# A product between the two halves of the sums, and other waits for the first gathers, in a two-layer graph network

### What does this kernel compute?

```python
def _ngcf_conv(x, W1, W2, src, dst, n_nodes):
    deg_out = jnp.clip(segment_sum(ones, src), 1.0)
    deg_in = jnp.clip(segment_sum(ones, dst), 1.0)
    norm = rsqrt(deg_out[src] * deg_in[dst])
    h_src, h_dst = x[src], x[dst]
    msg = (h_src @ W1 + h_src * h_dst @ W2) * norm[:, None]
    return x @ W1 + segment_sum(msg, dst)

h = relu(_ngcf_conv(x, W1_1, W2_1, edge_src, edge_dst, n))
h = _ngcf_conv(h, W1_2, W2_2, edge_src, edge_dst, n)
return _layernorm(x + h)
```

### What does the change do?

In each step of the two layers TensorE now sums the first four chunks of the batch, then does the product of two steps before, then sums the other chunks; before, the product came first. GpSimd's wait for sums is written in another form, with the same value as before in most batches. In layer one, batches 6 and 7, which waited for nothing, now wait after four, eight and twelve gathers until 10, 13 and 16 degree lookups are done. In layer two batch 2 waits for the first and second sum, where it waited for none, and batches 3 to 7 wait for one sum more than before.

```diff
--- before.py
+++ after.py
@@ -624,6 +624,7 @@
 RINGS = (8, 3)
 BANKS = 3
 HALF_BATCH = 4
+SOONER = ({}, {2: 2, 3: 1, 4: 1, 5: 1, 6: 1, 7: 1})
 
 
 COUNT_STEPS = [(0, 3), (0, 1, 2, 3, 4)]
@@ -844,8 +845,10 @@
             for b in range((BEGUN, 0)[l], BATCHES):
                 for i in range(BATCH[b]):
                     c = FIRST[b] + i
+                    if l == 0 and b < RING and i % HALF_BATCH == 0 and c > FIRST[BEGUN]:
+                        pool.wait_ge(k.degree_met, 8 * AHEAD + (2, 5, 8)[(c - FIRST[BEGUN]) // HALF_BATCH - 1])
                     if i % HALF_BATCH == 0:
-                        done(pool, summed, sums_of(b - RING) - 1 + i // HALF_BATCH)
+                        done(pool, summed, 2 * (b - RING) + 1 + i // HALF_BATCH + SOONER[l].get(b, 0))
                     nc.gpsimd.indirect_dma_start(out=rows[:, b % RING, i], out_offset=None, in_=tables[l],
                                                  in_offset=bass.IndirectOffsetOnAxis(ap=k.row_i[:, c:c + 1], axis=0)).then_inc(gathered[b % RING], 16)
 
@@ -867,10 +870,11 @@
 
                 pe.wait_ge(semaphore, first if turn is None else turn * more + first)
 
-            def add_up(b, turn=None):
-                until(sel_made, b + 1, turn, STEPS_A_ROUND)
-                until(split, b + 1, turn, STEPS_A_ROUND)
-                for i in range(BATCH[b]):
+            def add_up(b, turn=None, from_chunk=0, to_chunk=8):
+                if from_chunk == 0:
+                    until(sel_made, b + 1, turn, STEPS_A_ROUND)
+                    until(split, b + 1, turn, STEPS_A_ROUND)
+                for i in range(from_chunk, min(BATCH[b], to_chunk)):
                     c = FIRST[b] + i
                     for g in range(GROUPS):
                         if BEGINS[g] == c and g >= BANKS:
@@ -926,9 +930,10 @@
                         meet(LOOKUPS[s], i)
                 if s == 1 and l == 0:
                     pe.wait_ge(k.lanes_back, EARLY)
+                add_up(s, turn, 0, HALF_BATCH)
                 for g in ended(s - 2):
                     multiply(g, turn)
-                add_up(s, turn)
+                add_up(s, turn, HALF_BATCH, BATCH[s])
                 for g in ended(s - 1):
                     turn_over(g, turn)
                 if s in COUNT_AT[l]:
```

### Where does the old version spend its time?

One profiled execution on the slowest core, in us unless ns is written; L12 is line 12 of the kernel. 1 busy time (PEld: TensorE's weight loads), 2 busy tenths in 40 slices (PEclk: granted clock), 3 DMA queues, 4 the chain that ended last, 5 costly groups with the idle time before them and its releaser, 6 DMA issues. The chain is left out here.

```text
span 1120.2 us, 33831 instructions
## 1 busy us (share of the span) xinstructions
PE 814.0 (73%) x13162; PEld 748.6 (67%) x13162; DVE 976.5 (87%) x2390; ACT 742.0 (66%) x2763; POOL 807.6 (72%) x813
## 2 busy tenths in 40 slices
PE   0688568887888876877773677777777776777775
PEld 0587356777887876776672666676667666766675
DVE  8889888999999997777773569999999999998997
ACT  2312245988988997776771457776777677876774
POOL 8277775777777777777755777777777777777770
PEclk9999877898989989888886779998998999998997
DMA  9997211222222222222223244445444444444334
GB/s 207 193 294 282 59 34 49 70 69 70 79 66 70 79 68 68 69 69 55 68 68 93 52 83 88 89 96 116 95 85 89 93 96 86 91 91 95 84 76 67
DMA packets 148692, 105.09 MB, mean 94 GB/s; under 512 B 115768, under 2 KB 128760, under 8 KB 147836
## 3 DMA queue, kind: packets, MB, share of 16 engines
q1 hardware_dynamic: 123176, 71.17, 23.9%
q0 software_dynamic: 25216, 32.50, 15.9%
q10 hardware_dynamic: 212, 0.42, 0.1%
HBM read 58.92 MB, written 45.11 MB: 93 GB/s over the span
## 5 line engine op out<-in xcount | busy, mean ns | idle before, releaser
L849 POOL DMA_INDIRECT c_rows<-table,k_row_i x394 | 378.7, 961 | 136.6 <-issue 118.9
L849 POOL DMA_INDIRECT k_rows<-table,k_row_i x346 | 347.8, 1005 | 114.2 <-issue 103.9
L908 PE MATMUL c_out<-k_wcat,c_uvt 128*128 128x64 f32 x1516 | 206.6, 295 | 70.0 <-ACT c_uvt L990 67.8
L908 PEld LDWEIGHTS c_out<-k_wcat,c_uvt 128*128 128x128 f32 x1516 | 200.7, 211 | 84.2 <-ACT c_uvt L990 54.3
L981 ACT ACTIVATE c_sum<-c_sum,k_xh 128x64 f32<-128x64 f32 x762 | 163.8, 307 | 140.6 <-DVE c_sum L1200 139.7
L1141 DVE TENSOR_SCALAR c_sel<-k_place,k_grid 128x512 bf16<-128x512 f16 (+1 forms) x788 | 245.3, 380 | 0.0
L968 ACT ACTIVATE c_own<-k_xh 128x64 f32<-128x64 f32 x762 | 195.2, 387 | 0.0
L882 PE MATMUL c_sum<-c_rows,c_sel 128*128 128x64 bf16 x4701 | 165.7, 201 | 39.6 <-DVE c_rows L1151 37.8
L882 PEld LDWEIGHTS c_sum<-c_rows,c_sel 128*128 128x128 bf16 x4701 | 162.1, 103 | 43.8 <-issue 43.6
L882 PE MATMUL c_sum<-c_yr,c_sel 128*128 128x64 bf16 x1567 | 177.6, 206 | 2.8 <-DVE c_lo L1171 2.8
L882 PE MATMUL c_sum<-c_rest,c_sel 128*128 128x64 bf16 x1567 | 176.6, 207 | 0.0
(11 more groups left out here) (210 smaller groups left out, 1220.2 us busy)
## 6 DMA issues: line engine op xcount, KB each, us to landing
table<-c_y SPq DMA_DIRECT2D x47, 384.0 KB
out<-c_y SPq DMA_DIRECT2D x47, 256.0 KB, 2.6
c_res<-in_x SPq DMA_DIRECT2D x46, 256.0 KB
table<-k_xh SPq DMA_DIRECT2D x4, 1820.0 KB
c_rows<-table,k_row_i POOLq DMA_INDIRECT x394
k_rows<-table,k_row_i POOLq DMA_INDIRECT x346
table<-k_xh SPq DMA_DIRECT2D x1, 3575.0 KB
table<-k_xh SPq DMA_DIRECT2D x1, 1040.0 KB
```

The source lines that it names most:

```text
L849: nc.gpsimd.indirect_dma_start(out=rows[:, b % RING, i], out_offset=None, in_=tables[l], in_offset=bass.IndirectOffsetOnAxis(ap=k.row_i[:, ...
L908: last = nc.tensor.matmul(out_bank(g)[:, n, :], uvt[:, g % 2, n, :], weights, start=True, stop=True)
```

### How fast was the old version?

| what | value |
|---|---|
| time, median of three runs | 1128.49 us (1125.21 to 1129.66) |
| the profiled execution's own time | 1121.79 us |
| its span in the profile | 1120.2 us |
| busy, VectorE | 976.5 us (87%) |
| busy, TensorE matmul | 814.0 us (73%) |
| busy, GpSimd | 807.6 us (72%) |
| busy, ScalarE | 742.0 us (66%) |
| gathers L849 in layer one | 346, from 118.5 to 579.3 us |
| gathers L849 in layer two | 394, from 597.0 to 1094.5 us |
| mean granted TensorE clock | 0.899 of full speed |

### What was expected?

The gather queue on GpSimd was taken to bound both layers. It was to wait about 1.5 us more in all: 1128.5 + 1.5 = 1130.0 us, range 1123.0 to 1135.5, with no change the likeliest (0.67).

### Did it help?

Change in run time: +0.75%.

The changed kernel took 1135.17 us (median, 1130.23 to 1137.39) against 1126.11 us before (1122.24 to 1129.66): ratio 1.0075, 95% interval 1.0057 to 1.0094, so it is slower, by 9.06 us of the medians or under one per cent. The profiled execution took 1136.56 us (span 1134.9 us). The two profiled spans lie 14.7 us apart, more than the medians, since the one of before was a short execution (1121.79 us).

| stretch | before | after | difference |
|---|---|---|---|
| start to the first gather of layer one | 118.5 | 119.9 | +1.4 |
| gathers of layer one | 460.8 | 469.8 | +9.0 |
| last gather of layer one to the first of layer two | 17.8 | 20.9 | +3.1 |
| gathers of layer two | 497.5 | 499.1 | +1.6 |
| last gather to the end | 25.7 | 25.3 | -0.4 |

What follows compares the result with a forecast made beforehand.

Steps and rivals of the forecast that it cites:

- a lasting delay of the queue of gathers moves the end: Both layers: GpSimd's gather queue sets the length, so every lasting delay or gain of it moves the end.
- layer two would lose nothing: Layer two: later waits on batches 2 to 7 find their sums ready, the product has microseconds to spare; 0 expected.
- the pause of the first gathers: Layer one: the pause after four gathers, under 1 us, is absorbed by the queue's waits for sums.
- the sixth lookup would come free: Layer one, steps 2, 3 and 4: the product no longer holds up this lookup; gain estimated at 4 us in all.
- ScalarE's ReLU, waiting for the later product, would hold up the square root behind it: Layer one's lookup steps: the in-order root ends near 176, VectorE waits for it, some 3 us later a step.
- the queue's extra waits: Layer one: GpSimd's gather queue waits about 1.5 us more in all, giving 1130.0 us.
- lose some 3 us to the square root: Layer one's lookup steps: VectorE must wait for the root behind the ReLU, some 3 us later a step.
- The first halves: Layer one: they come 1 us sooner in step 3, about 2 us later in step 4, 3 us in step 5.
- The way to a real loss: Layer one: VectorE's whole lag, about 7 us by step 5, reaches the gather queue undiminished, 1135.5 us; slower given 0.18.
- a kernel in which ScalarE holds nobody up: Layer one: the favourable case, in which the 4 us from the lookups come back, 1124.5 us; faster given 0.15.

### Why was the prediction right in part of its mechanism and short in its size?

**The main cause.** The change is slower (ratio 1.0075) because in the five steps of layer one that look up degrees the product with the weights now lies between a step's last lookup and the next step's first. (Three of the five, steps 2 to 4, have a product.) With these five steps put back and all else changed, the kernel took 1127.47 us against 1126.33 us before (ratio 1.0014, 0.9987 to 1.0040); with these five alone changed it lost 0.52% (0.36% to 0.68%). In these steps TensorE and VectorE hand lookups to and fro, eight a step, and the pace of the step is theirs, not that of the gathers: before the change step 3 took 15.2 us (161.19 to 176.41), while eight gathers at 1.25 us need 10. The queue of gathers falls back in these steps and does not catch up. Its 93rd gather in layer one, behind them, starts as follows before the change, with it, with the square root moved ahead of the ReLU besides, and with the five steps put back:

```profile
247.50 0.94 POOL L849 DMA_INDIRECT k_rows<-table,k_row_i  x1 [0.30 <-issue]
255.31 0.95 POOL L852 DMA_INDIRECT k_rows<-table,k_row_i  x1 [0.30 <-issue]
251.12 1.43 POOL L852 DMA_INDIRECT k_rows<-table,k_row_i  x1 [0.30 <-issue]
247.00 0.94 POOL L852 DMA_INDIRECT k_rows<-table,k_row_i  x1 [0.30 <-issue]
```

The change puts the queue 7.8 us back here, and its last gather of layer one 10.4 us (589.66 against 579.25).

TensorE's timeline gives the balance of a step: the fifth, sixth and eighth lookup of step 3 and the first of step 4, before and then after.

```profile
165.56 0.48 PE L864 MATMUL k_p_count<-k_deg,c_hot_t 128*128 128x392 f16 x1 [0.82 <-DVE c_picks L1117]
...
169.80 0.52 PE L864 MATMUL k_p_count<-k_deg,c_hot_t 128*128 128x392 f16 x1
...
172.43 0.49 PE L864 MATMUL k_p_count<-k_deg,c_hot_t 128*128 128x392 f16 x1 [0.17 <-DVE c_picks L1117]
...
175.97 0.33 PE L864 MATMUL k_p_count<-k_deg,c_hot_t 128*128 128x392 f16 x1
```

```profile
169.39 0.49 PE L867 MATMUL k_p_count<-k_deg,c_hot_t 128*128 128x392 f16 x1 [0.82 <-DVE c_picks L1122]
...
171.45 0.49 PE L867 MATMUL k_p_count<-k_deg,c_hot_t 128*128 128x392 f16 x1 [0.94 <-DVE c_picks L1122]
...
174.05 0.48 PE L867 MATMUL k_p_count<-k_deg,c_hot_t 128*128 128x392 f16 x1 [0.17 <-DVE c_picks L1122]
...
182.05 0.33 PE L867 MATMUL k_p_count<-k_deg,c_hot_t 128*128 128x392 f16 x1
```

Between the fifth and the sixth lookup TensorE's time went from 4.24 us (165.56 to 169.80) to 2.06 us (169.39 to 171.45), and between the eighth and the next step's first from 3.54 us (172.43 to 175.97) to 8.00 us (174.05 to 182.05). A gain of 2.2 us stands against a loss of 4.5 us. In the first place VectorE had other work to do meanwhile (the own part added to the sums, the low-order part of the hidden rows, two pairs of selection matrices) and lost 2.00 us; in the second it has only two elementwise products and the norms left. What GpSimd's gathers then wait for is the lag of these steps: in layer one the waits for sums grew from 10.3 to 19.0 us.

**What held.** That a lasting delay of the queue of gathers moves the end: the 7.8 us were not made up for. That layer two would lose nothing: with the new order there alone the ratio was 1.0011 (0.9998 to 1.0024), nothing clear of noise. That the pause of the first gathers, 0.70 us, would vanish in later waits: with the new waits alone the kernel was not slower, 0.9975 (0.9955 to 0.9995). That the sixth lookup would come free: VectorE's wait for lookups fell from 8.6 to 3.9 us, 4.7 us against an estimate of 4. And that ScalarE's ReLU, waiting for the later product, would hold up the square root behind it: VectorE waits 13.6 us for it, where it had waited 0.3 us.

**The term that was mis-sized.** The forecast, 1130.0 us, put the queue's extra waits at 1.5 us and found no change the likeliest outcome; they grew by 8.7 us, and 1135.17 us was measured. Three numbers were too small. A step was to lose some 3 us to the square root; it lost 2.97, 5.17 and 5.18 us in steps 2, 3 and 4. The first halves (the sums of a batch's first four chunks) were to come 1 us sooner in step 3, then 2 and 3 us later; the gathers that wait for them came 1.6 us later in step 3 (175.45 against 173.83), 4.8 us later in step 4 (193.29 against 188.51) and 6.7 us later in step 5 (205.75 against 199.10). And the waits for second halves (1.34, 1.09 and 1.04 us in steps 3 to 5) were left out of the sum.

The clock has a part in this whose size no run isolates. In steps 3 and 4 the product ran at half clock before and after (3.51 and 3.63 us, then 3.65 and 3.66), as the forecast had reckoned, but in step 2 it went from 1.57 to 2.37 us and in step 5 from 2.00 to 3.65 us. The rows show windows of the lookup steps, before and after: the length, TensorE's busy time with its matmuls in brackets, the granted clock as a share of full speed, the DMA share and GB/s.

```profile
150.00:175.00 25.00, 18.64 (x239) 0.73 0.17 34
175.00:200.00 25.00, 19.69 (x265) 0.80 0.22 55
```

```profile
150.00:175.00 25.00, 16.49 (x177) 0.65 0.17 33
175.00:200.00 25.00, 19.75 (x204) 0.60 0.15 33
```

Of the two levels, 1.2 and 2.4 GHz, the lower is granted longer after the change, in stretches in which TensorE stops between lookups. The Trainium skill (Perfetto Trace Analysis, Matmul Optimizations) says that the matmul engine scales its power with its use, and that matmuls should therefore run back to back. The trace agrees in the number of matmuls, which fell with the clock from 239 to 177 and from 265 to 204; the busy time of the second window did not fall.

The way to a real loss that the prediction named, VectorE's whole lag of about 7 us handed on to the queue, 1135.5 us, is what happened in the lookup steps: the queue stood 7.8 us later behind them. It should have been the main case, since the queue already waited 4.35 and 4.99 us for first halves in steps 3 and 4 before the change and so had nothing left to absorb a lag with. That 1135.17 us still lies in the range given, 1123.0 to 1135.5, is luck in part. The range was counted from 1128.49 us, the median of three runs, and the kernel before took 1126.11 us in the comparison; from there the same 7 us give 1133.1 us.

**The chain that was left out.** The prediction charged the loss to the square root's place behind the ReLU alone, and priced a kernel in which ScalarE holds nobody up at 1124.5 us. In the traces the square root is one of two chains. With it moved ahead of the ReLU the kernel still took 1133.25 us (ratio 1.0060, 1.0034 to 1.0087): VectorE's 13.6 us for the square root went, its wait for lookups rose from 3.9 to 10.9 us, and the 93rd gather came 3.6 us later than before instead of 7.8. So in the profiles about half of the queue's lag stays; the interval of the time reaches from half of the loss to all of it and does not settle the share. The second chain lies on TensorE: product, second half, turning over, and only then the next lookup. The Trainium skill (PSUM — Partial Sum Buffer, Engine vs sequencer instructions) says that ScalarE's queue is strictly first in, first out, and that matmuls start and complete in program order. The trace agrees on both engines: degrees found at 175.41 had their square root at 181.55, behind the ReLU, and the next lookup came at 182.05, behind the turning over at 181.01.

**A second, smaller loss** was in no term: the gap between the last gather of layer one and the first of layer two was 17.3 to 17.8 us in the four profiles with the old order in layer one's last steps, and 18.6 to 20.9 us in the four with the new one. ScalarE's timeline of step 47, the last full one, shows where, before (last gather at 579.25) and after (at 589.66):

```profile
573.39 2.04 ACT L968 ACTIVATE c_own<-k_xh 128x64 f32<-128x64 f32 x8
575.30 0.62 ACT L1001 ACTIVATE k_xh<-c_out 128x512 f32<-128x512 f32 x1
```

```profile
583.79 2.04 ACT L973 ACTIVATE c_own<-k_xh 128x64 f32<-128x64 f32 x8
587.93 0.60 ACT L1006 ACTIVATE k_xh<-c_out 128x512 f32<-128x512 f32 x1 [2.10 <-PE c_out L912]
```

The product of two steps before used to be done while TensorE waited for rows; now it waits for the first half, and the ReLU, 2.10 us later, opens the chain that ends the layer. That this makes the 1 to 3 us is read from profiles; no run changed these steps alone. Something may also be lost in the other steps of layer one: from its 93rd to its last gather four profiles with the new order there took 333.0 to 335.0 us, and two with the old one 331.5 and 331.8 us; that too is not isolated by a run. With the lookup steps put back, the rest of the change cost at most 0.40%. Why the new waits alone came out slightly faster (ratio 0.9975) stays open.

### What carries over to other kernels?

Before moving an instruction within an engine's order, follow every consumer through the in-order queues behind it, also those on the same engine: the piece that was stalled by it is freed, but whatever stands behind its new place now waits. In a stretch where two engines hand work to and fro, ask for each place of the loop how much other work the partner has there; a long piece belongs where the partner has most. And where the bottleneck queue already waits, take a lag upstream at full size.

### What did the runs show of the hardware?

The six kernels of the experiments were timed in two sets, each beside the kernel before, and the sets ran on two different chips. The kernel before took 1126.33 us in the first set and 1134.13 us in the second. The gathers show a difference too: with the old order in layer one their mean was 1005 ns in the profile of the kernel before and 1028 ns in that of the kernel with only layer two changed, which ran in the second set. Whether the chip makes the difference is not shown by a run. Either way a time of one set should not be read against times of the other.
